# Sorted experts: issue order of the indirect row transfers on GpSimd and of ScalarE's last copies

### What does this kernel compute?

```python
logits = x @ router                       # 4096 tokens, 8 experts (block moe0 adds a router bias)
top_w, top_i = top_k(softmax(logits), 2)
h = gelu(x @ w1[e] + b1[e])               # 128 -> 512, for the two experts e of the token
y = h @ w2[e] + b2[e]                     # 512 -> 128
out = sum over the two of top_w * y       # moe0 adds a shared expert's output
```

### What does the change do?

Two things. On GpSimd both scatters of a tile are issued one after the other, and those of the next tile only when both have landed; before, each pick waited only for its own previous transfer. The gathers of pairs 0 to 3 get the same rule, those of pairs 4 to 7 keep the old one. On ScalarE, behind the last unit, x of a pair is copied from the bank ahead of scaling the next pair, where before the scaling ran one pair further ahead.

```diff
             take_rows(0, 0)
             groups(act, slot, [scale_at, keep_at, turn_at] if tail.turned else [scale_at, keep_at])
-            for i in after_units[0:2]:
-                scale_first(i)
+            scale_first(after_units[0])
             for i in after_units:
                 keep_x(i)
-                if i + 2 < PAIRS:
-                    scale_first(i + 2)
+                if i + 1 < PAIRS:
+                    scale_first(i + 1)
                 if tail.turned:
                     tail.act(act, i)
...
             for t in range(TILES):
                 part = part_of_pair[t // PT]
+                if t > 0:
+                    pool.wait_ge(sorted_in[0], 16 * t)
+                    pool.wait_ge(sorted_in[1], 16 * t)
                 for k in range(2):
-                    if t > 0:
-                        pool.wait_ge(sorted_in[k], 16 * t)
                     pool.indirect_dma_start(rows_dram[part][:, :], bass.IndirectOffsetOnAxis(ap=slots[:, k, t:t + 1], axis=0),
                                             core.normed[:, t, :], None).then_inc(sorted_in[k], 16)
 
             def gather(i, rows):
                 for n in rows:
                     k, t = n % 2, i * PT + n // 2
-                    if t > 0:
+                    if t > 0 and i in after_units:
                         pool.wait_ge(found_in[k], 16 * t)
+                    elif t > 0 and k == 0:
+                        pool.wait_ge(found_in[0], 16 * t)
+                        pool.wait_ge(found_in[1], 16 * t)
```

### What does the profiler show before the change?

The page is one execution under the profiler, slowest core; times in us unless marked ns, Lnnn a source line. Parts: engine busy times, 40 slices in busy tenths (PEclk is TensorE's granted clock), DMA queues, the critical chain, the costliest instruction groups (busy, mean ns, idle before and its releaser), DMA issues. The chain is left out here.

```text
span 4474.1 us, 61531 instructions
## 1 busy us (share of the span) xinstructions
PE 3125.6 (70%) x17232; PEld 2195.9 (49%) x17233; DVE 2472.1 (55%) x6348; ACT 2046.5 (46%) x4587; POOL 1287.6 (29%) x1300
## 2 busy tenths in 40 slices
PE   3558985598367888788886888887581777600598
PEld 1116753478334656456563655655481555400476
DVE  5867855412447766487873444453133555599444
ACT  3437634345243888588883444442361333200132
POOL 1002211152404766276651000000533011156000
PEclk9779987799775999989997888887795666655699
DMA  1440011247300000000000000002571000000000
GB/s 32 71 83 6 5 48 46 68 134 212 81 24 20 1 1 0 20 1 1 0 1 18 1 0 0 0 0 61 166 218 36 0 0 0 2 0 0 20 0 19
DMA packets 143166, 156.24 MB, mean 35 GB/s; under 512 B 23657, under 2 KB 108860, under 8 KB 142620
## 3 DMA queue, kind: packets, MB, share of 16 engines
q1 hardware_dynamic: 128282, 131.28, 10.7%
q0 software_dynamic: 8192, 16.79, 1.3%
q10 hardware_dynamic: 6528, 6.29, 1.0%
HBM read 102.91 MB, written 39.87 MB: 32 GB/s over the span
## 5 line engine op out<-in xcount | busy, mean ns | idle before, releaser
L2556 POOL TENSOR_TENSOR local_size<-local_size,local_half_powers 128x8 f32<-128x8 f32 x128 | 256.5, 2004 | 200.8 <-DVE local_size L2622 196.8
L2260 PE MATMUL bank<-local_wqkv,local_shifted 128*128 128x512 f32 x384 | 213.7, 650 | 58.7 <-DVEq L2614 23.9
L107 POOL TENSOR_TENSOR branch_norm_shifted<-branch_norm_moments,eps 128x4 f32<-128x4 f32 x48 | 9.6, 200 | 843.0 <-DVE branch_norm_moments L100 842.9
L2065 DVE TENSOR_TENSOR ssm_mixer<-ssm_decay,bank 128x384 f32<-128x384 f32 x256 | 133.1, 551 | 201.8 <-PE bank L1727 177.4
L886 ACT ACTIVATE moe_hid<-bank,moe_record 128x128 f32<-128x128 f32 x640 | 182.9, 369 | 82.9 <-PE bank L793 81.2
L1111 DVE TENSOR_TENSOR moe_outs<-bank,moe_record 128x128 f32<-128x128 f32 x160 | 46.4, 291 | 310.2 <-PE bank L806 303.0
L1877 ACT ACTIVATE ssm_decay<-bank 128x384 f32<-128x384 f32 x256 | 120.2, 490 | 191.5 <-PE bank L1700 133.6
L2444 ACT ACTIVATE local_probs<-bank,local_peak 128x128 f32<-128x128 f32 x512 | 182.1, 379 | 9.7 <-issue 8.4
L1412 PE MATMUL bank<-ident,attn_scaled 128*128 128x128 f32 x32 | 8.9, 435 | 249.6 <-DVE attn_scaled L1377 249.6
L793 PE MATMUL bank<-moe_rows_t,moe_record 128*128 128x128 f32 x1280 | 178.6, 285 | 0.0
L806 PE MATMUL bank<-moe_seconds,moe_hid 128*128 x1280 | 176.4, 282 | 2.3 <-DVE moe_outs L1111 1.7
(11 more groups left out here) (602 smaller groups left out, 9411.5 us busy)
## 6 DMA issues: line engine op xcount, KB each, us to landing
moe_record<-in_moe_records_dram SPq DMA_DIRECT2D x160, 322.0 KB, 3.7
moe_sorted_rows<-moe_found SPq DMA_DIRECT2D x20, 512.0 KB, 6.2
moe_rows_in<-moe_sorted_rows SPq DMA_DIRECT2D x80, 128.0 KB, 3.5
moe_sorted_outs<-moe_outs SPq DMA_DIRECT2D x80, 128.0 KB, 3.7
rwkv_kept<-rwkv_keep SPq DMA_DIRECT2D x8, 768.0 KB, 13.8
rwkv_gate<-rwkv_kept SPq DMA_DIRECT2D x8, 512.0 KB, 3.6
moe_seconds<-in_moe_records_dram SPq DMA_DIRECT2D x16, 256.0 KB, 4.9
rwkv_values<-rwkv_sent_v ACTq DMA_DIRECT2D x16, 128.0 KB
```

The source lines that it names most:

```text
L2065: dve.tensor_tensor(mixer[:, slot, :], decay[:, u % 2, :], scored, ALU.mult).then_inc(mixer_done, 1)
L2260: pe.matmul(bank[:], shifted[:, at, t * P:(t + 1) * P], wqkv[:, part * INNER:(part + 1) * INNER], start=True, stop=True).then_inc(a_up, 1)
L2556: pool.tensor_tensor(part, part, half_powers[:], ALU.pow).then_inc(scaled, 1)
```

### How fast was the old version?

| | before |
|---|---|
| median of 3 runs | 4473.41 us (4471.59 to 4475.23) |
| profiled execution | 4475.92 us, span 4474.1 us, mean granted clock 0.821 |
| GpSimd (POOL) | 1287.6 us busy, 29% |
| TensorE matmuls (PE) | 3125.6 us busy, 70% |
| scatter issues (L919) | 128, 124.0 us busy, 153.9 us idle before them |
| gather issues (L927) | 128, 123.1 us busy, 161.9 us idle before them |

### What happened to the run time?

The edit cost 1.8% of the run time.

| | before | after |
|---|---|---|
| median | 4472.60 us (8 runs, 4466.60 to 4476.79) | 4551.98 us (8 runs, 4548.06 to 4555.40) |
| ratio | | 1.0177, 95% interval 1.0166 to 1.0189 |
| profiled execution | 4475.92 us, span 4474.1 us | 4554.62 us, span 4552.8 us |

The change makes the kernel 79.4 us slower; 17 us were forecast. The page of the kernel after has the scatters at line L919 as before and the gathers at L930. Columns: busy time and mean ns of one, then the idle time before them and what ended most of it.

The account below looks back on a forecast made before the run. Where the units start, the scatters were taken to set the time. Terms: 10 + 16 us for the starts, 6 for gathers and second-half scatters, -15 for the tails, sum +17 us, 4490 us, range 4479 to 4504 us.

Parts of the forecast that it names:

- the start of the units: First units wait for 16 tiles: sorted rows some 17 us later, 10 us showing in first block, about 16 in second.
- What a tile of scatters costs: GpSimd's scatters: 1.26 us to second issue, then landing, 3.6 to 3.8 us a tile, about 1.1 us more than before.
- the 7 us of slack behind the shared expert: First block: rows there at about 962.5 us, TensorE held by shared expert until 969.46, so 7 us of delay hidden.
- The second half of the scatters: Scatters after the first units: may hold the second part a little; 6 us in all together with the gathers.
- The gathers: Pairs 0 to 3 beside the units: first pair's four tiles about 4 us later, half showing in each block.
- The tails: Behind the units, ScalarE's new order ends VectorE's 3.78 us wait for x: 7 us a block, 15 us gained.
- The way to the other side: Lone transfer pair lands faster: tile costs only 0.3 us more, 8 us in all; tails return 15 or more: 4467 us.

### Why was the prediction wrong?

The kernel is 79.4 us slower (4551.98 against 4472.60 us); forecast were 17 us, with 31 us at the top of the range. The direction was right, and so was the mechanism for the start of the units. What failed was the size of a tile of scatters, which came out 0.50 us too small, and above all the step that took the rest of the scatters and the gathers for nearly hidden: 6 us were put down for both together, and they cost 48 us. The main cause is that GpSimd now stands until its own last scatters and gathers have landed: a tile of two scatters takes 4.26 us where it took 2.53 us. For the scatters this is shown: when each tile waited for the pair of scatters two tiles back, a tile took 2.53 us again, the stretch from the first scatter to the first gather fell from 342.3 to 278.9 us for both blocks (279.2 before), and the kernel took 4483.27 us. For the gathers only the cost of their new waits is shown, 26 us; no run lets them wait for the pair before the last.

- **What a tile of scatters costs.** The prediction took the second issue, 1.26 us, and a landing of 2.3 to 2.5 us: 3.6 to 3.8 us. It measured 4.26 us. With one semaphore for both transfers and one wait (in SyncE too) it measured 3.75 us, so issue and landing came out right as a sum and 0.50 us of the second wait were missing. The sum fits partly by luck: the landing itself is 2.2 us, and another 0.29 us pass from it to the next issue even behind one wait. For one transfer of this size (128 rows of 512 B) the Trainium skill, page "DMA: Bandwidth & Descriptors", section "Anatomy of one DMA — SWDGE (gpsimd) path", gives about 2.0 us fixed plus the bytes at 436 GB/s, an estimate of 2.15 us for 64 KB; the trace agrees, with 2.2 us.
- **The start of the units.** Forecast were 10 us in the first block and 16 us in the second; measured were 15.9 us and 24.7 us. Most of both misses is the missing 0.50 us, 7.5 us over 15 tiles. In the first block the first rows were loaded 23.1 us later (983.06 against 960.05 us) and the units started 15.9 us later, so the 7 us of slack behind the shared expert were read right.
- **The second half of the scatters.** This and the next step are the largest that failed. The prediction held that it "may hold the second part a little" and gave this and the gathers 6 us together, about 2 us of them to this. Beside the record loads a tile of scatters took 5.7 us, so the last one was issued at 1067.59 us instead of 1016.82 us; SyncE, which has to know that all 32 tiles have landed, stood 12.5 us with the next row loads and the store of a finished result behind it (11.2 us in the second block), and TensorE stood 9.94 and 8.92 us for these rows and went on at a granted clock of 0.50 for some us (6 us in the first block). From the first unit to the first gather the first block took 9.2 us longer and the second 12.7 us. With the scatters' waits changed alone the kernel took 4530.70 us, 57 us more than before, and the stretch up to the first gather alone was 62.5 us longer.
- **The gathers.** The prediction took the first pair's four tiles to come about 4 us later and let half of that show, 2 us a block, and counted no later pair. The first pair's last gather did come 3.7 and 4.6 us later than before, counted from the first gather, but the delay grew from pair to pair, to 11.4 and 15.0 us at the last gather of pair 3, and all of it showed: from the first gather to pair 4's first the blocks took 11.3 and 15.1 us longer. ScalarE stood before its scalings 22.0 us instead of 10.0 us in the second block and 15.4 us instead of 7.8 us in the first. With the gathers' waits changed alone the kernel took 4498.92 us, 26 us more.
- **The tails.** Forecast were 15 us back; ScalarE's order changed alone gave 4455.81 us, 17.5 us less, and 14.4 us in the full change's trace. VectorE's wait for the copy of x fell from 3.78 to 0.73 us. This term held.
- **The way to the other side** was that a lone pair lands faster. It did not: on quiet queues 2.2 us from issue in both kernels (the 2.6 us in the median before came from scatters beside the loads).

The sum by measured terms, counted from each block's first scatter: 16.7 + 24.5 at the starts, 9.2 + 12.7 up to the first gathers, 26.3 for the gathers, -14.4 for the tails, 75.0 us in the two blocks.

### What carries over to other kernels?

In this kernel a transfer's landing was free only while its engine had another issue to make meanwhile. Where a wait is moved from "the same slot's last transfer" to "all of my last transfers", each round costs what the other issue used to hide (1.73 us a tile here, 0.50 us of them the second wait), and behind it look for whatever waits for the last round: the start of the next part as much as the first. If two transfers must be waited for together, let them count on one semaphore and wait once, always for the full sum, or wait for the round before the last one, which cost nothing for the scatters here.

### What did the runs show of the hardware that I had not expected?

- Two waits on two semaphores ahead of one indirect transfer of GpSimd cost 0.50 us more than one wait on one semaphore when GpSimd really stands in them (idle 2.03 against 1.53 us) and nothing when their semaphores are there already (idle 0.30 us in both cases). In which instruction the 0.50 us lies no run shows.
- Waits that would allow four scatters under way gained nothing on quiet queues over waits that allow two: 1.265 us an issue in both kernels. With a landing 2.2 us from issue no more than two are ever under way there.
- Beside row and record loads that kept the DMA engines about 90% busy (82% the loads and stores, 8% the scatters; 3200 to 3244 us of the kernel before) a scatter landed 3.2 to 5.5 us after its issue, 4.0 us in the median, against 2.2 us on quiet queues. Where the landing is waited for, in the changed kernel, a tile took 5.74 us there instead of 4.26 us.
